# 1024-wide C products on GpSimd, the two-operand links of the gate chain on GpSimd, and new places for the TensorE jobs

### What is the reference?

```python
# x (8, 2048, 256); d_inner 512, 16 states, 4 conv taps; 8 experts, the best 2 are used
xn = layernorm(x)
xc, z = split(fc1(xn) @ in_proj_w.T)
u = silu(causal_conv(xc));  dt_low, Bm, Cm = split(u @ x_proj_w.T)
dt = softplus(dt_low @ dt_proj_w.T + dt_proj_b)
h[t] = exp(dt[t] * A) * h[t-1] + (dt[t] * u[t]) * Bm[t]      # for each channel and each of 16 states
y[t] = sum over states of h[t] * Cm[t]                       # the "C products"
mamba = ((y + u * D) * silu(z)) @ out_proj_w.T @ fc2_w.T + fc2_b
gates = softmax(xn @ Wg + bg); top 2, divided by their sum   # the "gate chain"
moe = sum over the top 2 of gate * (xn @ We[e] + be[e])
out = x + mamba + moe
```

### What does the change do?

- `multiply_c`: one GpSimd product for each unit, 128x1024 with the row of C broadcast over both halves, after the unit's second scan; before, one 128x512 product for each step. `prod` has three slots of a unit; before, five of a step. Products are turned one step later.
- Gate chain: only the reductions, the bias add, one add with a constant and the reciprocal stay on VectorE (7 links). The others go to GpSimd, comparisons as a subtraction and a comparison with zero (17 links; 24 in all).
- Step numbers and PSUM banks of all jobs are new. `gT` and `b_out` are held in two halves in the tile `small`, and `gT` is copied in two instructions.
- ScalarE's first decays wait only for the `dt` block that they read.

```diff
-TURN_LAG = (7, 7, 6, 6) + (5,) * 28
+TURN_LAG = (8, 8, 7, 7) + (6,) * 28
-PROD_SLOTS = 5
+PROD_SLOTS = 3
-Q_YG = ((3,), (6,), (12,), (15,))
-Q_GT = (21,)
-Q_XC = ((5, 6), (14, 15), (16, 17), (21, 22))
-Q_Z = ((7, 8), (10, 11), (19, 20), (24, 25))
+Q_YG = ((0,), (2,), (14,), (16,))
+Q_GT = (4,)
+Q_XC = ((6, 7), (12, 13), (14, 15), (16, 17))
+Q_Z = ((2, 3), (4, 5), (18, 19), (19, 20))
...
-Q_DT = ((39,), (41,), (47,), (53,))
+Q_DT = ((34,), (36,), (49,), (54,))
...
-Q_TOP2 = tuple(range(32, 45))
-Q_E2 = 48
-Q_SHARE = (50, 51, 52, 53, 54, 55)
+Q_GATE_DVE = {27: (0,), 28: (1,), 31: (5,), 35: (10,), 39: (14,), 46: (18,), 47: (19,)}
+Q_GATE_POOL = {28: (2, 3, 4,), 32: (6, 7, 8, 9,), 36: (11, 12, 13,), 40: (15, 16, 17,), 48: (20, 21, 22, 23,)}
+Q_E2 = 45
...
-        prod = sb("prod", [P, PROD_SLOTS, CT])
+        prod = sb("prod", [P, PROD_SLOTS, HK, CT])
...
-            def multiply_c(ck, i):
+            def multiply_c(ck, m):
-                pool.wait_ge(scan_done, ck.count(STEPS, i + 1))
+                pool.wait_ge(scan_done, ck.count(STEPS, HK * (m + 1)))
...
-                wait(pool, prod_turned, ck.count(STEPS, unit_before(PROD_SLOT, i) + 1))
-                pool.tensor_tensor(prod[:, PROD_SLOT[i], :], h[:, m % H_SLOTS, kk, :], c_wide[:, C_SLOT[m], :],
-                                   ALU.mult).then_inc(prod_ready, 1)
+                wait(pool, prod_turned, ck.count(STEPS, HK * (unit_before(PROD_SLOT, m) + 1)))
+                pool.tensor_tensor(prod[:, PROD_SLOT[m], :, :], h[:, m % H_SLOTS, :, :],
+                                   c_wide[:, C_SLOT[m], :].unsqueeze(1).to_broadcast([P, HK, CT]), ALU.mult).then_inc(prod_ready, 1)
...
+            def top2(f, n):            # on GpSimd
+                pool.wait_ge(gate_chain, f.count(N_GATE, n))
+                if n == 2:
+                    pool.tensor_tensor(eq, lg, best, ALU.subtract).then_inc(gate_chain, 1)
+                elif n in (3, 12):
+                    apart(pool, passed)
+                    pool.tensor_scalar(eq, eq, 0.0, 1.0, ALU.is_equal, ALU.mult).then_inc(gate_chain, 1)
+                elif n in (4, 13):
+                    pool.tensor_tensor(r, eq, order, ALU.mult).then_inc(gate_chain, 1)
...
-                        multiply_c(ck, q)
+                        if q % HK == HK - 1:
+                            multiply_c(ck, q // HK)
...
-                if q == 0:
-                    act.wait_ge(dt_ready, ck.count(DT, DT))
+                if m % NSTATE == 0:
+                    act.wait_ge(dt_ready, ck.count(DT, k + 1))
...
             def scan(ck, q):
-                wait(dve, prod_ready, ck.count(STEPS, q - HK * H_SLOTS + 1))
+                if kk == 0:
+                    wait(dve, prod_ready, ck.count(UNITS, m - H_SLOTS + 1))
...
             def turn_prod(ck, i):
-                pe.wait_ge(prod_ready, ck.count(STEPS, i + 1))
+                pe.wait_ge(prod_ready, ck.count(UNITS, i // HK + 1))
```

More of the change, by code:

```diff
@@ L40 @@
 Q_XNT = ((0,), (1,))
-Q_YG = ((3,), (6,), (12,), (15,))
-Q_GT = (21,)
-Q_XC = ((5, 6), (14, 15), (16, 17), (21, 22))
-Q_Z = ((7, 8), (10, 11), (19, 20), (24, 25))
[L45 to L49, removed]
-Q_DT = ((39,), (41,), (47,), (53,))
[L51 to L59, removed]
-Q_TOP2 = tuple(range(32, 45))
-Q_E2 = 48
-Q_SHARE = (50, 51, 52, 53, 54, 55)
-Q_STATS = (24, 25, 26, 27)
+Q_YG = ((0,), (2,), (14,), (16,))
+Q_GT = (4,)
+Q_XC = ((6, 7), (12, 13), (14, 15), (16, 17))
+Q_Z = ((2, 3), (4, 5), (18, 19), (19, 20))
+Q_LOGIT = (7, 8)
+Q_LOGIT_TURN = (25,)
+Q_OUT = ((23, 24), (34, 35), (36, 37), (38, 39))
+Q_XD = (26, 27, 28, 29)
+Q_BC = (47,)
+Q_DT = ((34,), (36,), (49,), (54,))
+Q_DUT = ((52,), (57,))
+Q_DUT_LATE = ((6,), (9,))
+Q_MOE = ((10, 11), (21, 22), (30, 31), (32, 33), (40, 41), (43, 44), (45, 46), (47, 48), (48, 49), (50, 51), (52, 53), (55, 56), (57, 58), (59, 60), (60, 61), (61, 62))
+Q_ACC = (40, 8)
+Q_GATE_Y = (2, 4, 16, 18)
+Q_EDGE = (9, 10, 11, 12, 13)
+Q_EDGE_ADD = 20
+Q_SILU = 24
+Q_GATE_DVE = {27: (0,), 28: (1,), 31: (5,), 35: (10,), 39: (14,), 46: (18,), 47: (19,)}
+Q_GATE_POOL = {28: (2, 3, 4,), 32: (6, 7, 8, 9,), 36: (11, 12, 13,), 40: (15, 16, 17,), 48: (20, 21, 22, 23,)}
+Q_E2 = 45
+Q_STATS = (22, 24, 26, 28)
 Q_AGGR = 31
-Q_NORM = 32
-Q_LOAD_X, Q_STORE_C, Q_LOAD_RES = 6, 38, 48
+Q_NORM = 34
+Q_LOAD_X, Q_STORE_C, Q_LOAD_RES = 6, 34, 48
 XNT, LOGIT, LOGIT_TURN, XC, XDBL, BC, DELTA, DUT = "xnT", "logit", "logit_turn", "xc", "xd", "bc", "dt", "duT"
@@ L90 @@
 SIDE_AT = {job: i for i, job in enumerate(SIDE)}
[L92 to L95, removed]
+BANK = {**numbered(XNT, (1, 2)), (LOGIT, 0): 1, (LOGIT_TURN, 0): 1, **numbered(XC, (0, 1, 2, 0)),
+        (XDBL, 0): 3, (BC, 0): 0, **numbered(DELTA, (3, 0, 3, 0)), **numbered(DUT, (2, 1)),
+        **numbered(DUT_LATE, (3, 2)), (GT, 0): 1, **numbered(YG, (0, 3, 0, 3)), **numbered(OUT, (0, 1, 2, 1)),
+        **numbered(Z, (0, 2, 1, 3)), **numbered(MOE, (3, 2, 2, 0, 2, 1, 3, 2, 1, 0, 1, 2, 3, 2, 1, 3))}
 BANK_JOBS = [sorted((job for job in PLACES if BANK[job] == bank), key=lambda job: PLACES[job][0])
@@ L146, in mamba_moe_kernel @@
     HIST = TAPS - 1
-    G0 = 64
+    BT0, L0 = 64, 96
     BC0 = 32
@@ L176, in mamba_moe_kernel @@
         w_exp = sb("w_exp", [P, 2, KT, NE * DM], F32R)
-        b_out_at = sb("b_out_at", [P, DM])
-        b_out = b_out_at[G0:G0 + NE + 1, :]
         w_gate = sb("w_gate", [P, 2, KT, NE], F32R)
@@ L200, in mamba_moe_kernel @@
         small = sb("small", [P, CT])
-        logitT = small[0:NE, :]
-        bcT = small[BC0:BC0 + 2 * NSTATE, :]
-        gT = small[G0:G0 + NE + 1, :]
+        gT = [small[at:at + NE + 1, 0:CT // 2] for at in (0, 32)]
+        b_out = [small[at:at + NE + 1, CT // 2:CT] for at in (0, 32)]
+        bcT = small[BT0:BT0 + 2 * NSTATE, :]
+        logitT = small[L0:L0 + NE, :]
         xdR = sb("xdR", [P, CT], F32R)
@@ L297, in mamba_moe_kernel @@
         out_ready = sem("out_ready")
-        N_LOADS = 18 + KT + TB
+        N_LOADS = 16 + 2 * len(b_out) + KT + TB
         N_MEMSETS = 6 + NE
@@ L378, in mamba_moe_kernel @@
         N_NORM = 4 + TB
-        N_GATE = len(Q_TOP2) + len(Q_SHARE)
+        N_GATE, N_TOP2 = 24, 18
+        N_GT = 2
         def moe_added_at(ck, i, j):
@@ L411, in side_taken @@
             return {
-                GT: (gT_ready, b.count(1, 1)), YG: (yd_ready, b.count(DT, k + 1)),
+                GT: (gT_ready, b.count(2, 2)), YG: (yd_ready, b.count(DT, k + 1)),
                 OUT: (out_ready, b.count(TB, k + 1)), Z: (z_ready, ck.count(DT, k + 1)),
@@ L441, in unit_before @@
             return at
-        PROD_SLOT = [i % PROD_SLOTS for i in range(STEPS)]
+        PROD_SLOT = [m % PROD_SLOTS for m in range(UNITS)]
         X_SLOT = [q % X_BANKS for q in range(STEPS)]
@@ L503, in _ @@
                 (s_gate, Wg.rearrange("(k p) e -> p k e", p=P)),
-                (b_out[0:NE, :], be),
-                (b_out[NE:NE + 1, :], fc2_b.rearrange("(a n) -> a n", a=1)),
-            ]
+            ]
+            for rows in b_out:
+                loads.append((rows[0:NE, :], be))
+                loads.append((rows[NE:NE + 1, :], fc2_b.rearrange("(a n) -> a n", a=1)))
             for k in range(KT):
@@ L545, in load_c @@
                     apart(sp, passed)
-                wait(sp, prod_ready, ck.count(STEPS, HK * (unit_before(C_SLOT, m) + 1)))
+                wait(sp, prod_ready, ck.count(UNITS, unit_before(C_SLOT, m) + 1))
                 apart(sp, passed)
@@ L672, in gate_y @@
                 pool.tensor_tensor(wide[:, k, :], wide[:, k, :], sz[:, k, :], ALU.mult).then_inc(yg_ready, 1)
-            def multiply_c(ck, i):
-                m, kk = i // HK, i % HK
-                pool.wait_ge(scan_done, ck.count(STEPS, i + 1))
-                if kk == 0:
-                    pool.wait_ge(c_loaded[C_SLOT[m]], ck.count(C_LOADS[C_SLOT[m]], 16 * (m // C_SLOTS + 1)))
-                wait(pool, prod_turned, ck.count(STEPS, unit_before(PROD_SLOT, i) + 1))
-                pool.tensor_tensor(prod[:, PROD_SLOT[i], :], h[:, m % H_SLOTS, kk, :], c_wide[:, C_SLOT[m], :],
-                                   ALU.mult).then_inc(prod_ready, 1)
+            def multiply_c(ck, m):
+                pool.wait_ge(scan_done, ck.count(STEPS, HK * (m + 1)))
+                pool.wait_ge(c_loaded[C_SLOT[m]], ck.count(C_LOADS[C_SLOT[m]], 16 * (m // C_SLOTS + 1)))
+                wait(pool, prod_turned, ck.count(STEPS, HK * (unit_before(PROD_SLOT, m) + 1)))
+                pool.tensor_tensor(prod[:, PROD_SLOT[m], :, :], h[:, m % H_SLOTS, :, :],
+                                   c_wide[:, C_SLOT[m], :].unsqueeze(1).to_broadcast([P, HK, CT]), ALU.mult).then_inc(prod_ready, 1)
             def scale_b(ck, m, t):
@@ L696, in scale_b @@
                                    1.0, ALU.mult, ALU.mult).then_inc(xb_pool, 1)
+            def top2(f, n):
+                lg, eq, r, k1, l2, k2 = (gw[:, i, :, :] for i in range(6))
```

(72 more changed lines are left out.)

### What did one profiled run look like?

The page is one execution under the profiler, slowest core; times in us unless marked ns, Lnnn a source line. Parts: engine busy times, 40 slices in busy tenths (PEclk is TensorE's granted clock), DMA queues, the critical chain, the costliest instruction groups (busy, mean ns, idle before and its releaser), DMA issues.

```text
span 4030.0 us, 92878 instructions
## 1 busy us (share of the span) xinstructions
PE 3707.4 (92%) x24616; PEld 3072.4 (76%) x24616; DVE 3691.7 (92%) x4936; ACT 3305.2 (82%) x6297; POOL 3657.7 (91%) x4442
## 2 busy tenths in 40 slices
PE   4899999999999999999999999999999999999998
PEld 2777777777777777777777777777777777777777
DVE  2999999999999999999999999999999999999996
ACT  2988888888888887888878888888888888888885
POOL 1899999999999999999999999998999999999997
PEclk8999999999999999999999999999999999999999
DMA  2222222222222222223222222222222222222222
GB/s 68 74 80 84 86 86 80 87 78 86 84 82 87 79 84 83 87 79 88 80 83 85 83 85 81 81 86 84 80 88 79 86 84 85 82 83 81 80 83 66
DMA packets 210661, 331.03 MB, mean 82 GB/s; under 512 B 25449, under 2 KB 78194, under 8 KB 210082
## 3 DMA queue, kind: packets, MB, share of 16 engines
q1 hardware_dynamic: 210082, 324.37, 26.2%
HBM read 306.46 MB, written 17.83 MB: 80 GB/s over the span
## 4 chain that ended last, share of the span: by engine, by line
PE 58%; issue 15%; POOL 11%; DVE 10%; ACT 3%; DVEq 1%; POOLq 0%; SPq 0%; DMA 0%; ACTq 0%
PE ps_j L1108 26%; PE ps_x L1226 16%; PE ps_a L1237 13%; POOL prod L681 6%; DVE h L1050 5%; POOL xb L695 2%; PE ps_j L1197 2%; DVE u L978 1%; POOL wide L666 1%; DVE xnT L996 1%; DVE acc L1038 1%; POOL dt L659 1%; ACT dA L857 1%; ACT xb L834 1%; POOL state L704 1%
## 5 line engine op out<-in xcount | busy, mean ns | idle before, releaser
L681 POOL TENSOR_TENSOR prod<-h,c_wide 128x512 f32<-128x512 f32 x2048 | 2638.6, 1293 | 249.6 <-DVE h L1050 164.0
L1050 DVE TENSOR_TENSOR_SCAN h<-dA,state,ps_x 128x512 f32<-128x512 f32 x2048 | 2586.5, 1270 | 232.8 <-PE ps_x L1226 148.7
L857 ACT ACTIVATE dA<-dt,A 128x512 f32<-128x512 f32 x2048 | 1468.0, 717 | 146.8 <-DVE h L1050 126.3
L834 ACT ACTIVATE xb<-duT,bc 128x256 f32<-128x256 f32 x3072 | 1431.5, 499 | 110.6 <-PE ps_x L1226 108.9
L1226 PE MATMUL ps_x<-ident,xb 128*128 128x128 f32 x8192 | 1255.8, 276 | 161.8 <-DVE h L1050 72.9
L1226 PEld LDWEIGHTS ps_x<-ident,xb 128*128 128x128 f32 x8192 | 975.8, 141 | 549.1 <-issue 194.5
L1237 PE MATMUL ps_a<-ident,prod 128*128 128x128 f32 x8192 | 1210.2, 273 | 25.3 <-ACT yT L847 24.6
L1237 PEld LDWEIGHTS ps_a<-ident,prod 128*128 128x128 f32 x8192 | 954.8, 141 | 32.0 <-issue 31.2
L1108 PE MATMUL ps_j<-w_exp,xnT 128*128 128x512 f32 x3072 | 924.1, 417 | 0.8 <-ACT duT L820 0.8
L1108 PEld LDWEIGHTS ps_j<-w_exp,xnT 128*128 128x128 f32 x3072 | 520.6, 190 | 67.6 <-ACT duT L820 1.1
L1108 PE MATMUL ps_j<-xnT,w_xz 128*128 128x512 f32 x1536 | 482.8, 423 | 22.7 <-DVE xnT L996 20.3
(11 more groups left out here) (125 smaller groups left out, 2533.0 us busy)
## 6 DMA issues: line engine op xcount, KB each, us to landing
c_wide<-c_rows SPq DMA_DIRECT2D x1024, 256.0 KB, 3.1
xin<-in_L_attn_x_dram SPq DMA_DIRECT2D x32, 512.0 KB, 4.8
acc<-in_L_attn_x_dram SPq DMA_DIRECT2D x32, 512.0 KB, 4.2
out_dram<-acc SPq DMA_DIRECT2D x128, 128.0 KB, 1.7
h<-in_L_attn_in_proj_w_dram SPq DMA_DIRECT2D x1, 1024.0 KB
dt<-in_L_ffn_We_dram SPq DMA_DIRECT2D x1, 1024.0 KB
u<-in_L_ffn_We_dram SPq DMA_DIRECT2D x1, 1024.0 KB
c_rows<-small SPq DMA_DIRECT2D x32, 32.0 KB, 2.6
```

The source lines that it names most:

```text
L681: pool.tensor_tensor(prod[:, PROD_SLOT[i], :], h[:, m % H_SLOTS, kk, :], c_wide[:, C_SLOT[m], :], ALU.mult).then_inc(prod_ready, 1)
L834: act.activation(xb[:, XB_SLOT[m], t, :], duT[:, t, half * HD:(half + 1) * HD], ACT.Identity, scale=bc[:, ck.part, t, n:n + 1]).then_inc(x ...
L857: act.activation(dA[:, q % DT, :], dt[:, ck.part, k, :], ACT.Exp, scale=A[:, k, n:n + 1]).then_inc(dA_ready, 1)
L1050: dve.tensor_tensor_scan(h[:, m % H_SLOTS, kk, :], dA[:, q % DT, :], ps_x[X_SLOT[q]][:], state[:, slot_before(ck), n, k:k + 1], ALU.mult, ...
```

### How long did it take before?

| | before |
|---|---|
| time, median of 3 runs (lowest to highest) | 4031.52 us (4030.56 to 4033.55) |
| profiled execution: its time; its span | 4031.79 us; 4030.0 us |
| granted clock of TensorE over the span, mean | 0.992 |
| busy: PE, PEld, DVE, ACT, POOL | 3707.4, 3072.4, 3691.7, 3305.2, 3657.7 us |
| share of the span: PE, DVE, POOL | 92%, 92%, 91% |

### Faster or slower?

Run time went up by 4.0%.

| | before | after |
|---|---|---|
| time, median of 4 runs (lowest to highest) | 4031.04 us (4025.36 to 4033.55) | 4189.98 us (4189.34 to 4193.02) |
| ratio to before, 95% interval | 1 | 1.0398 (1.038 to 1.0416) |
| granted clock of TensorE, mean over the span | 0.992 | 0.971 |

The change made the kernel 4.0% slower; 2% faster was forecast. The page of the kernel after: its span, busy time by engine, and the chain that ended last, by engine.

What follows compares the result with a forecast made beforehand. VectorE, TensorE and GpSimd were taken to bound the kernel together, with TensorE the new floor; TensorE waiting 70 us less and new places at zero took 4031.04 us to 3960, range 3865 to 4050.

Steps and rivals of the forecast that it cites:

- Three engines bound the steady state together: Steady state: in 122 us, about one chunk, VectorE is busy 113.0, TensorE 112.6, GpSimd 112.1 us; each waits some 9.
- VectorE's slow gate links stand while GpSimd's own instruction runs, and 222 us of them leave: VectorE's gate chain: links take 173 to 1153 ns for the same work; twelve leave, 222 us, 7.0 us a chunk.
- GpSimd ends some 3 us a chunk lighter, products 7 less and links 4.1 more: GpSimd, each chunk: 32 fewer products save 7 us, 17 added links cost 4.1 us, so some 3 us lighter.
- TensorE's work doesn't change and it will wait 70 us less: TensorE: same work, 112.6 us as new floor; waits 2.2 of its 9 us a chunk less, 32 times, 70 us.
- The new places could level or crowd; zero: New places of the jobs: could level TensorE's load further or crowd it; counted as zero.
- The strongest way to the other side, pairs in lumps and reductions behind GpSimd's queue, 4110 us: Paired products free buffers in twos, VectorE's reductions wait for GpSimd; two 1.3 us stalls a chunk, 4110 us; slower: 0.18.

### Why was the prediction wrong?

The time was 4190 us, not 3960, and the direction was wrong. The main cause is the one thing that was counted as zero, the new places of the jobs: with the pair products and the gate links kept and all jobs put back to their old places, the kernel took 4081.2 us, so the places cost 109 of the 159 us. Two moves by one step win back about as much: ScalarE's Silu block one step later, with the jobs that follow it, gave 53 us (4137.0), and the second z projection one step later another 43 (4093.5). The other 50 us belong to the pair products and the links, which were to give 70.

Point by point:

- **Three engines bound the steady state together.** Right, and it is why the rest went wrong: a queue that works in order and has no slack hands every wait on. Before the change, VectorE stood 7.3 us a chunk for its scans; after it, 17.6.
- **VectorE's slow gate links stand while GpSimd's own instruction runs, and 222 us of them leave.** Right. With products twice as long and the links left on VectorE, the same twelve links took 342 us, single ones 2.0 us on average against products of 2.4 us. In the kernel before, 216 of the 384 took over 0.4 us, and 215 of these ended within 60 ns behind the end of a GpSimd instruction, nearly always a product. The Trainium skill, "SBUF — State Buffer", section "Who interferes with whom", says that a VectorE instruction with two SBUF inputs and a GpSimd instruction that reads SBUF block each other for a whole instruction. The trace agrees for VectorE's side; GpSimd's products took 1255 to 1382 ns each, so no row here shows one that stood for a link. VectorE's busy time fell by 185 us, 5.8 a chunk and not 7.0, as the records of neighbouring instructions overlap: summed, they exceed its busy time by 335 us before and by 295 after.
- **GpSimd ends some 3 us a chunk lighter, products 7 less and links 4.1 more.** Wrong: 0.3 us (3657.7 to 3647.9 us in 32 chunks). The products were mis-sized. With the products paired and the whole gate chain on VectorE, GpSimd's busy time fell by 150 us, 4.7 a chunk; the links' move to it put 133 back (3508.0 to 3640.9), 4.2 a chunk, as forecast. The forecast took a fixed 0.22 us off for each product that goes, but part of that lies under the neighbouring instruction: in the trace of the changed kernel one starts at 2104.77 us while the one before it runs to 2104.80, and GpSimd's records, summed, exceed its busy time by 179 us before and by 102 with the pairs alone. Besides that GpSimd stood idle 1.6 us a chunk between dependent links.
- **TensorE's work doesn't change and it will wait 70 us less.** Wrong. The matmuls are the same, but TensorE was busy 74 us longer, as its clock fell after new stalls (mean 0.971, before 0.992), and idle 85 us longer (407, before 323). At one of the stalls it stood 2.05 us for ScalarE, and ran at 0.60 and 0.54 of full clock in the next two stretches of 2 us. With the two jobs moved, TensorE's busy time was 3711.7 us again, before 3707.4. The Trainium skill, "TensorE: Matmul & The Clock Gate", section "Why this matters for your kernels", warns of idle gaps between bursts of matmuls, since the clock drops to half behind them; the trace shows such drops behind gaps of 2.05 and 2.28 us, shorter than those the section warns of.
- **The new places could level or crowd; zero.** This is the step that failed: a term put at nothing, without a reason, that measured 109 us. The Silu block, 6.3 us of ScalarE, stood between the second and the third block that TensorE needs for its next unit; one step later TensorE's stall behind it was still 1.75 us, but the clock no longer fell there. The z projection stood in TensorE's queue ahead of the input for scan 5, while its PSUM bank was freed only at VectorE's step 4. Gate links, norm, clamps and `dt*u` stood together on GpSimd, and TensorE and ScalarE waited for it there. What stands behind what could be read from the step numbers and the engines' order; the length of the waits could not.
- **The strongest way to the other side, pairs in lumps and reductions behind GpSimd's queue, 4110 us** (two stalls of 1.3 us in each of 32 chunks make 4115). Its direction and its second half were right: with the old places the reductions stood 126 us for GpSimd, and that kernel was 50 us slower than before. The lumps did not show in VectorE's waits: with the pairs alone it stood 191.7 us for its scans, before 232.8.

What pairs and links cost at the old places: the pairs alone made the kernel 93 us slower (4124.2). VectorE worked 128 us longer there, 120 of it in links that stand behind longer products, and stood 41 less for its scans. The links' move to GpSimd gave 43 back (4081.2). Then VectorE worked 156 us less than before, but stood 126 at its reductions and 76 more for its scans, which is 46 of the 50 us. So the two belong together, but bring no gain together, and the forecast gain would have failed at the old places too. That VectorE's relief goes into hand-overs was read from the waits and not tried by itself; links with more room between them were not run. GpSimd's crowd was tried by moving the norm to steps 49 to 55: 47 us slower (4236.7), as TensorE then waited for GpSimd at steps 55 to 60 as well.

### What carries over to other kernels?

In a kernel whose three main engines are over 90% busy and work through their queues in order, a job's place is a term of the sum like any other: for each job that moved, ask what stands right behind it in its queue, and whether what it waits for is done a step earlier; two moves by one step were worth 53 and 43 us here. A short operation that is taken off a crowded engine is paid for by the hand-overs to and from the other engine, and these count with the lag of that engine's queue. Where one engine's long instruction makes another's short ones stand, making the long one longer makes them stand longer (222 to 342 us here). And what fewer instructions save is less than their records say where neighbouring records overlap (4.7 us a chunk here, 7 forecast).

### What did the runs show of the hardware that was not expected?

- TensorE's granted clock fell after single stalls of 2.05 and 2.28 us in a stretch otherwise dense with work; four transposes then took 1.06 us in place of 0.60. Not every stall is followed by a fall: with the Silu block moved, none came in the 28 middle chunks behind its stall of 1.75 us.
- On GpSimd a comparison with a constant on 128x32 takes 0.32 to 0.34 us, longer than a two-operand instruction on the same tile, 0.25.
- VectorE's addition of a constant to 128x4, with one SBUF operand, also stood behind GpSimd: 486 ns on average before, 1177 ns with the pair products alone. Of the 32 before, 23 took over 0.4 us, and each of these ended 23 to 30 ns behind the end of a GpSimd instruction.
